# Layer 1 of a recommendation tower, issued as four 32-column matmuls on the four column groups

**Trace summary.** One profiled execution on the slowest core, in us unless ns is written; L12 is line 12 of the kernel. 1 busy time (PEld: TensorE's weight loads), 2 busy tenths in 40 slices (PEclk: granted clock), 3 DMA queues, 4 the chain that ended last, 5 costly groups with the idle time before them and its releaser, 6 DMA issues.

```text
span 200.1 us, 3462 instructions
## 1 busy us (share of the span) xinstructions
PE 186.8 (93%) x1456; PEld 57.9 (29%) x1456; DVE 150.1 (75%) x148; ACT 56.4 (28%) x58; POOL 106.3 (53%) x114
## 2 busy tenths in 40 slices
PE   3997969699899999999999999999999999999993
PEld 1242323233232323232223222322322322322440
DVE  4869989955798996695699996776969996664502
ACT  4997399992110101112101011101111011111411
POOL 6877777877777777777777777422002002204000
PEclk9999999799999999999999999999999999999999
DMA  5941030301579241050100000000000000000000
GB/s 163 348 163 16 13 95 14 106 13 16 158 211 326 64 144 17 13 156 15 16 13 13 16 14 13 7 3 0 2 0 3 0 0 3 2 0 0 0 0 0
DMA packets 6919, 10.79 MB, mean 54 GB/s; under 512 B 2004, under 2 KB 4440, under 8 KB 6904
## 3 DMA queue, kind: packets, MB, share of 16 engines
q1 hardware_dynamic: 3832, 9.00, 13.8%
q0 software_dynamic: 3072, 1.58, 4.8%
HBM read 10.57 MB, written 0.00 MB: 53 GB/s over the span
## 4 chain that ended last, share of the span: by engine, by line
PE 72%; DVE 1%; ACT 0%; issue 0%; DVEq 0%
PE ps_t L634 26%; PE ps_z L648 23%; PE ps_x L669 11%; PE ps_t L628 4%; PE ps_t L679 3%; PE ps_t L656 2%; PE ps_x L608 2%; DVE prod L556 0%; PE ps_z L688 0%; ACT late_z L477 0%; DVE prod L559 0%; DVEq L555 0%
## 5 line engine op out<-in xcount | busy, mean ns | idle before, releaser
L546 DVE TENSOR_TENSOR prod<-ps_t,xt 128x1024 f32<-128x1024 f32 x100 | 115.6, 1216 | 30.8 <-PE ps_t L634 23.6
L434 POOL DMA_INDIRECT emb<-tbl,idx x96 | 94.1, 980 | 29.6 <-issue 28.6
L634 PE MATMUL ps_t<-xt,w_sb 32*128 32x512 f32 x360 | 58.8, 640 | 0.0
L648 PE MATMUL ps_z<-prod,ones 128*32 128x512 f32 x400 | 53.1, 604 | 0.0
L442 POOL TENSOR_TENSOR late_z<-late_z,tbl_oh 128x512 f32<-128x512 f32 x8 | 10.2, 1280 | 48.2 <-ACT tbl_oh L484 48.2
L634 PEld LDWEIGHTS ps_t<-xt,w_sb 32*128 32x128 f32 x360 | 19.8, 182 | 33.4 <-issue 20.3
L669 PE MATMUL ps_x<-late_z,late_w 128*128 128x512 f32 x48 | 23.8, 618 | 0.0
L503 DVE TENSOR_SCALAR hot_dve<-ids,ramp 128x2048 bf16<-128x2048 f16 x27 | 19.2, 760 | 1.7 <-PE ps_x L596 1.7
L648 PEld LDWEIGHTS ps_z<-prod,ones 128*32 128x32 f32 x400 | 8.0, 108 | 38.3 <-issue 29.9
L484 ACT ACTIVATE tbl_oh<-ps_x 128x512 f32<-128x512 f32 x8 | 4.8, 597 | 41.8 <-PE ps_x L669 41.8
L477 ACT ACTIVATE late_z<-ps_z 128x512 f32<-128x512 f32 x7 | 4.2, 598 | 36.5 <-PE ps_z L648 36.5
(11 more groups left out here) (65 smaller groups left out, 85.3 us busy)
## 6 DMA issues: line engine op xcount, KB each, us to landing
tbl_oh<-small_tables SPq DMA_DIRECT2D x3, 512.0 KB, 4.6
emb<-tbl,idx POOLq DMA_INDIRECT x96, 2.4
late_w<-w SPq DMA_DIRECT2D x1, 1280.0 KB
late_w<-w SPq DMA_DIRECT2D x2, 512.0 KB, 5.2
w_sb<-w_pairs SPq DMA_DIRECT2D x1, 704.0 KB, 4.0
tbl_oh<-small_tables SPq DMA_DIRECT2D x1, 640.0 KB, 8.1
w_sb<-w_pairs SPq DMA_DIRECT2D x1, 640.0 KB, 3.8
w_sb<-w_pairs SPq DMA_DIRECT2D x1, 576.0 KB, 3.9
```

Source lines behind the costliest of these rows:

```text
L434: nc.gpsimd.indirect_dma_start(emb[:, n % E_RING, t, u * D:(u + 1) * D], None, tables[field], bass.IndirectOffsetOnAxis(ap=idx[:, at:at + ...
L546: nc.vector.tensor_tensor(prod[:, g % PROD_RING, :].rearrange("p (i b) -> p i b", i=2), ps_t[PAIR[g]][:, :].rearrange("p (i b) -> p i b", ...
L634: last = nc.tensor.matmul(o, w_sb[s * D:(s + 1) * D, at:at + P], xt[s * D:(s + 1) * D, kk, :], start=True, stop=True)
L648: last = nc.tensor.matmul(ps_z[q * D:(q + 1) * D, :], ones[:, v * D:(v + 1) * D], prod[:, t // 2 % PROD_RING, t % 2 * B:(t % 2 + 1) * B], ...
```

**Starting point.**

- executions: 200.55, 200.64, 201.9 us; median 200.64 us
- the profiled execution: 201.93 us, of it the span of the profile 200.1 us
- granted TensorE clock over the span: 0.991

**Computes.**

```python
e = jnp.stack([tbl_f[ids[:, f]] for f in range(40)], axis=1)          # 512 x 40 x 32
out = jnp.einsum('bpd,pde,bpe->bp', e[:, iidx], bilinear, e[:, jidx]) # 512 x 780
h = jnp.concatenate([out, dense_ctx], axis=1)                         # 512 x 796
h = jnp.maximum(h @ W_top1 + b_top1, 0.0)                             # W_top1 796 x 512
h = jnp.maximum(h @ W_top2 + b_top2, 0.0)                             # W_top2 512 x 256
y = h @ W_top3                                                        # 512 x 1
```

**Modification.** Each layer 1 matmul of 128 output columns becomes four matmuls of 32 output columns. The q-th takes the columns `q * 32` to `q * 32 + 31` of the same weights and writes the partitions `q * 32` to `q * 32 + 31` of the same bank. All four read the same moving operand `zt[:, c, :]`. Accumulation flags, waits and the one semaphore increment (on the last matmul) stay.

```diff
@@ -653,8 +653,10 @@
                     c, m = LATE[k]
                     pe.wait_ge(multiplied, NG - 2 + m // 2)
                     pe.wait_ge(z_moved, c + 1)
-                    last = nc.tensor.matmul(ps_late[m], w1_sb[:, c, m * P:(m + 1) * P], zt[:, c, :],
-                                            start=True, stop=True)
+                    for q in range(FB):
+                        last = nc.tensor.matmul(ps_late[m][q * D:(q + 1) * D, :],
+                                                w1_sb[:, c, m * P + q * D:m * P + (q + 1) * D], zt[:, c, :],
+                                                start=True, stop=True)
                     last.then_inc(h1_made, 1)
                 elif what == "layer 1":
                     unit, m, c, first, is_last = EARLY_MM[k]
@@ -666,8 +668,10 @@
                         if unit >= 1:
                             pe.wait_ge(h1_kept, unit)
                     pe.wait_ge(z_moved, c + 1)
-                    last = nc.tensor.matmul(ps_x[:, :], w1_sb[:, c, m * P:(m + 1) * P], zt[:, c, :],
-                                            start=first, stop=is_last)
+                    for q in range(FB):
+                        last = nc.tensor.matmul(ps_x[q * D:(q + 1) * D, :],
+                                                w1_sb[:, c, m * P + q * D:m * P + (q + 1) * D], zt[:, c, :],
+                                                start=first, stop=is_last)
                     if is_last:
                         last.then_inc(h1_early, 1)
 
```

**Effect.** The kernel now needs 1.1% less time.

Fourteen executions of each kernel, taken in turn, gave a median of 199.97 us for the changed kernel (198.23 to 200.76) and 202.29 us for the kernel before (200.55 to 203.01). The ratio is 0.9891, with a 95% interval from 0.9864 to 0.9917: 1.1% faster. Both medians lie higher than the numbers of the prediction, 200.64 us before and 198.4 with the change. The prediction, 198.4 for 200.64, was a ratio of 0.9888.

A forecast was written before the change was run, and what follows sets the result against it. TensorE, busy 93% of the span, was taken to end last. Terms of -2.09, -0.33 and +0.17 us took the profiled 201.93 to 199.68; less 1.29 to the median, 198.39 us, range 197.8 to 200.8.

The forecast's parts named there:

- The price of a block of that shape: TensorE: a block of four 32-column matmuls behind a burst costs two passes of 0.43 us, 0.86 us.
- slow streams: Rival, chance 0.05: the four column groups slow each other, a block costs 1.06 us; +3.3 us, so 204.0 us.
- an edge per block: Rival, chance 0.08: each block drains before the next and costs 1.00 us, not 0.86; +1.67 us, so 202.3 us.
- Term 1 and 2, the early steps: Eleven early layer 1 steps beside a burst save 0.19 us each, -2.09; the twelfth, with two bursts behind, -0.33 us.
- Term 3, the late part: Late layer 1 matmuls cost 3.58 us instead of 3.51, +0.07; layer 2's first pass gets an edge, +0.10 us.
- The sum: Whole kernel: -2.09 - 0.33 + 0.17 = -2.25 us.
- VectorE's cover: VectorE idles 1.70 us or more behind each early step, so steps can shrink 0.19 us; idle falls from 1.80 to 1.6.
- the chance of 0.54 for faster by over 1%: Whole kernel: 198.63 us or less counts as faster; 0.54 of the mechanism's 0.74 was given to that.

The follow-up runs named there:

- early_only: The changed kernel with the four late layer 1 matmuls back at 128 columns; 198.0 us in one execution.
- late_only: The kernel before with only the four late layer 1 matmuls made four of 32 columns; 200.85 us in one execution.
- split_32: The changed kernel with the two matmuls of ten of twelve early steps put behind two successive bursts; 196.66 us, ratio 0.9732 to the kernel before.
- bursts_by_two_ring8: The changed kernel with bursts in pairs behind every second unit and ring `prod` of eight, not six; 205.75 us, ratio 1.0192 to the kernel before.
- apart_128: The kernel before with each early layer 1 step put between the two groups of a unit, at 128 columns; 211.9 us, ratio 1.051 to before.

**Why the prediction was right.**

- *The price of a block of that shape.* Forecast 0.86 us in a stream. Measured: 1.71 for two (177.15 to 178.86). Four column groups reading one operand with real weights run like the bursts, so neither slow streams nor an edge per block occurred. The Trainium skill's figure for three column tiles, 2.38x (TensorE: Matmul & The Clock Gate, Measured speedup vs the span model), would by itself have led to a slower kernel. It doesn't carry over to this case's stream, in which four tiles take the 0.86 us of one matmul of 128 columns.
- *Term 1 and 2, the early steps.* Forecast -2.09 and -0.33, together -2.42 us; the stage shows -2.51. A single step with its burst saves 0.20 us and not 0.19, a matter of rounding in the rows.
- *Term 3, the late part.* Forecast +0.07 and +0.10 us. Measured +0.06 (3.57 for 3.51) and +0.12 from layer 2's start to the last layer (8.15 for 8.03); early_only against late_only gives 0.16 for the two together.
- *The sum.* From the burst ahead of the first step to the last layer, 74.43 to 197.07 before and 72.98 to 193.29 after: 122.64 and 120.31 us, -2.33, where -2.25 was forecast.
- *VectorE's cover.* Its idle time behind a step went from 1.80 to 1.61 us, as forecast. TensorE's gain arrived whole, and no wait of TensorE grew by what the steps lost: its pairs of groups take 42.15 us in the stage, 42.10 before. What the prediction says of waits for VectorE, that stretches without layer 1 have them, is not all: the second unit behind most steps waits 0.38 us too. It does no harm to the forecast, since that wait moves with the step ahead of it.
- *What was not in it.* The two profiled spans lie 3.8 us apart. Only 2.33 of it is the change; the rest lies ahead of the first step, in the next but one section. The time in itself was less well forecast than its ratio: 198.39 us stood there, and the median is 199.97, because 200.64 was the median of three executions only. That the ratios agree to 0.0003 is in part luck, with an interval ten times as wide. And the chance of 0.54 for faster by over 1% was fair: at 1.1%, with an interval from 0.8 to 1.4%, it is close to that bound.
- *What was not seen.* The prediction looked at VectorE's idle time as cover only. The same rows show 1.8 us of idle time on one engine and waits of 0.38 us on the other in the second unit behind most steps, which is room for a better placing; split_32 used it, for more than the change itself gave.

**What to carry to other kernels.**

On an engine that streams, count the edges between unlike shapes, not only the instructions: here a matmul of 128 columns and four of 32 cost the same 0.86 us, and giving one the shape of its neighbour saved 0.20 us per meeting. The same four in another place saved 0.06, so the shape is chosen by what stands next to it, and at the end of such a run it can cost (0.16 us before layer 2). Once pieces cost no edge, they can be spread to even out two engines, and that was worth more than the edges.

**What the runs showed of the hardware that was not expected.**

TensorE's speed in the first third of the program explains the distance between the two profiled executions. Busy time and granted clock (the third number from the end, as a share of 2.4 GHz) by stretches, first of the profiled execution before, then of the one after. Ahead of the clock stand the five engines' busy times:

```profile
34.00:37.40 3.40, 1.62 (x28) 0.41 (x20) 3.40 (x4) 3.37 (x2) 2.61 (x3) 1.00 0.46 123
37.40:40.90 3.50, 3.31 (x32) 1.00 (x40) 2.67 (x5) 3.47 (x4) 2.77 (x3) 0.51 0.15 37
```

```profile
34.00:37.40 3.40, 1.40 (x24) 0.35 (x20) 3.40 (x4) 3.37 (x3) 2.48 (x4) 1.00 0.52 149
37.40:40.90 3.50, 3.50 (x56) 1.11 (x52) 3.27 (x5) 3.47 (x3) 2.89 (x3) 1.00 0.08 17
```

Before, TensorE ran from 37.4 to 40.9 us at 0.51 of its clock, that is at 1.2 GHz and not at 2.4. In the stretch ahead, 34.0 to 37.4 us, it had been busy for 1.62 us, since one-hot matmuls there wait 1.55 us for ScalarE. In the execution after, it waited just as long (1.58 us), was busy for 1.40 us, and kept its clock.

A smaller part lies earlier. At the start of the program the blocks of four one-hot matmuls follow each other at 0.43 us, and later at 0.22. The switch comes at 12.66 us in the execution after and at 13.51 in the one before:

```profile
12.24 0.63 PE L596 MATMUL ps_x<-hot_dve,tbl_last 125*32 125x512 bf16 x4
12.66 0.42 PE L596 MATMUL ps_x<-hot_dve,tbl_oh 125*32 125x512 bf16 x4
12.92 0.38 PE L596 MATMUL ps_x<-hot_dve,late_w 125*32 125x512 bf16 x4
```

```profile
13.09 0.62 PE L596 MATMUL ps_x<-hot_dve,late_w 125*32 125x512 bf16 x4
13.51 0.41 PE L596 MATMUL ps_x<-hot_dve,tbl_last 125*32 125x512 bf16 x4
13.75 0.38 PE L596 MATMUL ps_x<-hot_dve,tbl_oh 125*32 125x512 bf16 x4
```

That leaves the execution before 0.34 us behind (the next block of matmuls that waits for VectorE starts at 18.64 us in it, and at 18.30 in the one after). The burst ahead of the first layer 1 step starts at 74.43 us in the one and at 72.98 in the other, 1.45 us apart. Some 1.1 us of that come from the stretch at half clock, and nothing that was changed lies before it.

Of the changed kernel's fourteen executions, the eight with a mean clock of 0.991 took 199.9 to 200.8 us, three with 0.997 or 0.998 took 199.3 to 199.6, and three with 1.000 took 198.2 to 198.4. But the mean clock doesn't order the executions of every kernel. Of the seventeen of the kernel before that were taken beside split_32, five with 1.000 took 201.8 us, longer than seven with 0.996 or 0.997 at 200.5 to 201.1. The slow stretch at the start doesn't show in it: the granted clock reads 1.00 there too. In the trace of bursts_by_two_ring8 that stretch lasts until 15.58 us, and in that of apart_128 until 15.25; both keep their clock behind 37.4 us and yet reach the pair of groups that begins at 42.97 us in the changed kernel only at 44.13 and 44.12. The executions of the kernel before at 201.8 us may be of this kind; none of them has a trace.

The 1.45 us are more than half of what the change gives, so kernels that lie 1% apart are told apart here by stages of their traces, or by many executions in turn, and neither by one profile each nor by executions of the same mean clock. What decides when the speed rises at the start and whether it falls later was not tried.
